# Ordering a self attention's first weights by need, and starting the expert layer's normalisation and weights inside the stage before it

**Profile.** One profiled execution on the slowest core, in us unless ns is written; L12 is line 12 of the kernel. 1 busy time (PEld: TensorE's weight loads), 2 busy tenths in 40 slices (PEclk: granted clock), 3 DMA queues, 4 the chain that ended last, 5 costly groups with the idle time before them and its releaser, 6 DMA issues. The chain is left out here.

```text
span 2405.4 us, 37678 instructions
## 1 busy us (share of the span) xinstructions
PE 2271.8 (94%) x13320; PEld 1902.3 (79%) x13320; DVE 1446.7 (60%) x3266; ACT 1206.1 (50%) x2858; POOL 1169.3 (49%) x1535
## 2 busy tenths in 40 slices
PE   6999999999999999989999999799988889999977
PEld 4888888888888888868888888578867877888856
DVE  5666666666666666666666666632246446666644
ACT  4566666656666666565454444310025336556531
POOL 6666566655666555565344442222056235455432
PEclk9999999999999999999999999899988889999988
DMA  3111111111111001111111110111051011000000
GB/s 107 36 38 38 38 38 38 38 38 38 38 38 34 18 27 47 35 47 62 45 44 44 51 36 0 54 50 39 0 148 45 23 47 31 14 17 14 1 31 36
DMA packets 88590, 94.05 MB, mean 39 GB/s; under 512 B 17776, under 2 KB 65008, under 8 KB 88432
## 3 DMA queue, kind: packets, MB, share of 16 engines
q1 hardware_dynamic: 88432, 91.99, 12.1%
HBM read 85.68 MB, written 6.29 MB: 38 GB/s over the span
## 5 line engine op out<-in xcount | busy, mean ns | idle before, releaser
L540 POOL TENSOR_TENSOR self_probs<-self_probs,self_rsum 128x256 f32<-128x256 f32 x256 | 169.5, 662 | 334.2 <-DVE self_rsum L721 334.2
L192 PE MATMUL quad<-weights_split,hT_hi 128*128 128x512 f32 x768 | 318.9, 415 | 7.1 <-DVE weights_split L815 7.1
L194 PE MATMUL quad<-weights_split,hT_hi 128*128 128x512 f32 x768 | 303.4, 395 | 0.0
L193 PE MATMUL quad<-weights_split,hT_lo 128*128 128x512 f32 x768 | 301.9, 393 | 0.0
L2134 POOL TENSOR_SCALAR latent_probs<-latent_probs,latent_rsum 128x320 f32<-128x320 f32 x128 | 137.6, 1087 | 168.0 <-DVE latent_rsum L2192 168.0
L192 PEld LDWEIGHTS quad<-weights_split,hT_hi 128*128 128x128 f32 x768 | 145.1, 189 | 37.3 <-issue 10.2
L194 PEld LDWEIGHTS quad<-weights_split,hT_hi 128*128 128x128 f32 x768 | 144.7, 188 | 32.8
L706 DVE TENSOR_REDUCE self_top<-quad 128x1 f32<-128x256 f32 x256 | 107.6, 420 | 96.2 <-PE quad L194 92.4
L983 ACT ACTIVATE self_probs<-quad,self_nmax,self_rms_q 128x256 f32<-128x256 f32 x256 | 145.3, 568 | 38.6 <-DVE self_nmax L714 38.5
L193 PEld LDWEIGHTS quad<-weights_split,hT_lo 128*128 128x128 f32 x768 | 145.6, 190 | 20.1
L992 ACT CAST self_probsT_hi<-turns 128x256 fp32r<-128x256 f32 x256 | 95.0, 372 | 96.3 <-PE turns L1196 96.2
(11 more groups left out here) (357 smaller groups left out, 7155.3 us busy)
## 6 DMA issues: line engine op xcount, KB each, us to landing
weights_raw<-in_L_attn_Wq_dram SPq DMA_DIRECT2D x16, 512.0 KB, 3.9
weights_raw<-in_L_attn_Wk_dram SPq DMA_DIRECT2D x16, 512.0 KB, 5.0
weights_raw<-in_L_attn_Wv_dram SPq DMA_DIRECT2D x16, 512.0 KB, 5.9
weights_raw<-in_L_attn_Wo_dram SPq DMA_DIRECT2D x16, 512.0 KB, 6.7
weights_raw<-in_L_xattn_q_dram SPq DMA_DIRECT2D x8, 1024.0 KB, 5.4
context_raw_o<-in_L_xattn_o_dram SPq DMA_DIRECT2D x8, 1024.0 KB, 5.0
experts_raw<-in_L_experts_dram SPq DMA_DIRECT2D x8, 1024.0 KB, 5.1
latent_raw<-in_L_xattn_q_dram SPq DMA_DIRECT2D x4, 768.0 KB, 4.6
```

The source lines that it names most:

```text
L192: pe.matmul(out, a_hi, b_lo, start=start, stop=False)
L193: pe.matmul(out, a_lo, b_hi, start=False, stop=False)
L194: return pe.matmul(out, a_hi, b_hi, start=False, stop=stop)
L540: pool.tensor_tensor(row, row, rsum[:, u % 4:u % 4 + 1].broadcast_to([P, SEQ]), ALU.mult)\
```

**Timings so far.**

| what | value |
|---|---|
| measured time, median of three | 2403.72 us |
| the profiled execution's own time | 2407.96 us |
| its span | 2405.4 us |
| its mean granted clock | 0.97 |
| TensorE busy | 2271.8 us (94%) |
| VectorE busy | 1446.7 us (60%) |
| ScalarE busy | 1206.1 us (50%) |
| GpSimd busy | 1169.3 us (49%) |

**Reference program.**

```python
x = x + _L0_attn_ref(_layernorm(x, axis=-1), ...)      # self attention, 32 heads of 128
x = x + _L0_xattn_ref(_layernorm(x, axis=-1), ctx_4096, ...)  # 32 heads, 8 key/value heads
x = x + _L0_ffn_ref(_layernorm(x, axis=-1), L0_ffn_gate_w, L0_ffn_expert_w)  # 8 experts, the best 2

# _L0_attn_ref
q = (hidden_states @ Wq + bq).reshape(b, n, H, HD)     # k and v alike; q and k RMS-normalised
out = jnp.einsum('bhnm,bmhd->bnhd', attn, v).reshape(b, n, H * HD)
return out @ Wo + bo

# _L0_ffn_ref
logits = jnp.einsum('bsh,he->bse', x, gate_w)
topv, topi = jax.lax.top_k(logits, TOP_K)
w = jax.nn.softmax(topv, axis=-1)
out = jnp.einsum('bsh,eho,bse->bso', x, expert_w, w_e)
```

**Modification.** In self attention, the first group's weights are split in eight pieces: the key and value columns (512) of the four chunks, then the query columns (256) of the four. TensorE waits for one piece ahead of each chunk's product instead of for all ahead of the first. Of the eight additions of the output bias to x, two come ahead of the first keys and six behind the second ones. The norm of tiles 4 to 7 is moved to later places on all engines, and this norm takes its transposes through four PSUM banks instead of two.

At the seam, context attention loads experts 0 and 1 into the shared weight buffers when its own weights are spent, splits expert 0 in its last group's steps, and norms tiles 0 to 3 for the experts in its last steps. The expert block norms only tiles 4 to 7 and multiplies tiles 0 to 3 by expert 0 at its start.

```diff
@@ -134,8 +134,29 @@
         self.wq_ready = sem("wq_ready")
         self.wkv_ready = sem("wkv_ready")
 
+        self.raw_experts = take(self.raw, 0, 8, "p (r k n) -> p r k n", r=2, k=KC)
+        self.experts = [Parts(self.wq.hi[:, i], self.wq.lo[:, i]) for i in range(2)]
+        self.expert_loaded = [sem(f"expert{i}_loaded") for i in range(2)]
+        self.expert_hi_ready = sem("expert_hi_ready")
+        self.expert_ready = sem("expert_ready")
+
     def load_context(self, sp, io):
         sp.dma_start(self.raw_ctx, io["ctxT"].rearrange("(k p) n -> p k n", p=P)).then_inc(self.ctx_loaded, 16)
+
+    def load_expert(self, sp, io, e, par):
+        sp.dma_start(self.raw_experts[:, par, :, :],
+                     io["L0_experts"][ds(e, 1)].rearrange("a (k p) n -> p (a k) n", p=P))\
+            .then_inc(self.expert_loaded[par], 16)
+
+    def high_expert(self, act, k):
+        if k == 0:
+            act.wait_ge(self.expert_loaded[0], 16)
+        act.copy(self.experts[0].hi[:, k, :], self.raw_experts[:, 0, k, :]).then_inc(self.expert_hi_ready, 1)
+
+    def lower_expert(self, pool, k):
+        pool.wait_ge(self.expert_hi_ready, k + 1)
+        pool.tensor_tensor(self.experts[0].lo[:, k, :], self.raw_experts[:, 0, k, :],
+                           self.experts[0].hi[:, k, :].bitcast(F32), ALU.subtract).then_inc(self.expert_ready, 1)
 
     def load_q(self, sp, io, g):
         q_dram = io["L0_xattn_q"].rearrange("(k p) n -> p k n", p=P)
@@ -231,7 +252,7 @@
     def lo(self, dve, i):
         c, chunk = self.c, self.columns(i)
         dve.wait_ge(self.hi_ready, self.n0 + i + 1)
-        dve.tensor_tensor(self.pair.lo[:, :, chunk], self.banks[i % 2][:].rearrange("p (k t) -> p k t", k=KC),
+        dve.tensor_tensor(self.pair.lo[:, :, chunk], self.banks[i % len(self.banks)][:].rearrange("p (k t) -> p k t", k=KC),
                           self.pair.hi[:, :, chunk].bitcast(F32), ALU.subtract).then_inc(self.hT_ready, 1)
 
     def vector(self, dve, after=lambda i: None, tiles=range(TC)):
...
@@ -433,6 +454,7 @@
         outp_free = sem("outp_free")
 
         norm = Norm(core, hT, bo, bo_loaded)
+        norm.banks = [*core.turn, *core.turn, *core.outp, *core.outp]
         core.next_norm = following = Norm(core, hT)
         following.banks = core.score
         following.h_in = tok[:].rearrange("p (a b) n -> p a (b n)", a=2)
...
@@ -601,23 +624,29 @@
                     key_rms(new, 3)
                     normalise(new, 3)
 
-                for i in range(TC):
+                for i in range(CHUNKS):
                     norm.scale(pool, i)
-                    if i == CHUNKS - 1:
-                        pool.wait_ge(bo_loaded, 16)
-                        for done in range(CHUNKS):
-                            norm.add_bias(pool, done)
-                for c in range(CHUNKS):
-                    if c >= 2:
-                        weights_lo(first, 2 * c - 4)
+                pool.wait_ge(bo_loaded, 16)
+                norm.add_bias(pool, 0)
+                norm.add_bias(pool, 1)
+                for i in range(CHUNKS, CHUNKS + 2):
+                    norm.scale(pool, i)
+                key_means(first, 0)
+                key_rms(first, 0)
+                normalise(first, 0)
+                for i in range(CHUNKS + 2, TC):
+                    norm.scale(pool, i)
+                key_means(first, 1)
+                key_rms(first, 1)
+                normalise(first, 1)
+                for i in range(2, TC):
+                    norm.add_bias(pool, i)
+                for c in range(2, CHUNKS):
+                    weights_lo(first, 2 * c - 4)
                     key_means(first, c)
                     key_rms(first, c)
                     normalise(first, c)
-                    if c < 2:
-                        for i in range(2):
-                            norm.add_bias(pool, CHUNKS + 2 * c + i)
-                    else:
-                        weights_lo(first, 2 * c - 3)
+                    weights_lo(first, 2 * c - 3)
                 for h in range(HPG):
                     query_means(first, h)
                     query_rms(first, h)
@@ -810,28 +839,39 @@
 
                 dve.wait_ge(x_loaded[0], 16)
                 norm.vector(dve, tiles=range(CHUNKS))
+                def first_weights_lo(k, cols, done):
+                    dve.wait_ge(w_hi_ready, done)
+                    dve.tensor_tensor(w.lo[:, 0, k, cols], raw[:, k, cols], w.hi[:, 0, k, cols].bitcast(F32), ALU.subtract)\
+                        .then_inc(w_ready, 1)
+
                 for k in range(KC):
-                    dve.wait_ge(w_hi_ready, k + 1)
-                    dve.tensor_tensor(w.lo[:, 0, k, :], raw[:, k, :], w.hi[:, 0, k, :].bitcast(F32), ALU.subtract)\
-                        .then_inc(w_ready, 1)
+                    first_weights_lo(k, slice(W, 3 * W), k + 1)
                 dve.wait_ge(x_loaded[1], 16)
-                for i in range(CHUNKS, TC):
+                for i in range(CHUNKS, CHUNKS + 2):
                     norm.statistics(dve, i)
+                for k in range(KC):
+                    first_weights_lo(k, slice(0, W), KC + k + 1)
+                take_keys(first, 0)
+                values_lo(first, 0)
+                norm.statistics(dve, CHUNKS + 2)
+                key_sums(first, 0)
+                norm.statistics(dve, CHUNKS + 3)
+                take_keys(first, 1)
+                values_lo(first, 1)
+                key_sums(first, 1)
                 dve.wait_ge(gain_loaded, 32)
                 dve.scalar_tensor_tensor(gain[:], gains[:, 0:1], float(P) ** -0.5, gains[:, 1:2],
                                          ALU.mult, ALU.mult).then_inc(gain_ready, 1)
                 dve.wait_ge(gain_ready, 1)
-                for c in range(2):
-                    take_keys(first, c)
-                    values_lo(first, c)
-                    key_sums(first, c)
-                    for i in range(2):
-                        norm.lo(dve, CHUNKS + 2 * c + i)
+                norm.lo(dve, 4)
                 queries_lo(first, 0)
+                norm.lo(dve, 5)
                 keys_lo(first, 0)
                 query_squares(first, 0)
+                norm.lo(dve, 6)
                 queries_lo(first, 1)
                 keys_lo(first, 1)
+                norm.lo(dve, 7)
                 dve.wait_ge(core.bias_added, norm.biased + TC)
                 for c in range(2, CHUNKS):
                     take_keys(first, c)
@@ -1048,25 +1088,29 @@
 
                 norm.scalar(act, tiles=range(CHUNKS))
                 act.wait_ge(raw_loaded, 48)
-                for k in range(KC):
-                    act.copy(w.hi[:, 0, k, :], raw[:, k, :]).then_inc(w_hi_ready, 1)
-                for i in range(CHUNKS, CHUNKS + 2):
-                    norm.normalise(act, i)
-                for c in range(2):
-                    values_hi(first, c)
-                    square_keys(first, c)
-                    for i in range(CHUNKS + 2 * c, CHUNKS + 2 * c + 2):
-                        norm.hi(act, i)
-                        if i + 2 < TC:
-                            norm.normalise(act, i + 2)
-                act.wait_ge(gain_ready, 1)
+                for cols in (slice(W, 3 * W), slice(0, W)):
+                    for k in range(KC):
+                        act.copy(w.hi[:, 0, k, cols], raw[:, k, cols]).then_inc(w_hi_ready, 1)
+                values_hi(first, 0)
+                square_keys(first, 0)
+                norm.normalise(act, 4)
+                norm.normalise(act, 5)
+                values_hi(first, 1)
+                square_keys(first, 1)
                 queries_out(first, 0)
                 queries_hi(first, 0)
+                norm.hi(act, 4)
+                norm.hi(act, 5)
+                norm.normalise(act, 6)
+                norm.normalise(act, 7)
+                act.wait_ge(gain_ready, 1)
                 keys_hi(first, 0)
                 square_queries(first, 0)
+                norm.hi(act, 6)
                 queries_out(first, 1)
                 queries_hi(first, 1)
                 keys_hi(first, 1)
+                norm.hi(act, 7)
                 for c in range(2, CHUNKS):
                     weights_hi(first, 2 * c - 4)
                     values_hi(first, c)
@@ -1127,13 +1171,15 @@
                     n, bank = use(PROJ_USES, what, i, st)
                     out = core.proj[bank]
                     if part == 0:
-                        if what == "kv" and i == 0 and st.half == 0:
-                            pe.wait_ge(w_ready, st.n * (PIECES // HALVES) + KC)
+                        if what == "kv" and i == 0 and st.half == 0 and st.group:
+                            pe.wait_ge(w_ready, st.n * (PIECES // HALVES) + PIECES)
                         if st.group == 0:
                             tiles = st.half * CHUNKS + (i + 1 if what == "kv" else CHUNKS)
                             pe.wait_ge(norm.hT_ready, norm.hT_chunks(tiles))
```

(117 more changed lines are left out.)

**Outcome.** The edit hardly moved the run time (-0.46%).

The changed kernel took 2390.96 us (median of 20 runs, 2386.52 to 2396.29), the kernel before 2401.14 us (20 runs, 2394.30 to 2408.48): ratio 0.9954, 95% interval 0.9946 to 0.9962. By the ratio that is 2401.14 x 0.0046 = 11.0 us, by the interval 9.1 to 13.0 us. The two profiled executions lie 16.1 us apart (spans 2405.4 and 2389.3 us); the one of before took 2407.96 us, near the upper end of its kernel's range, so their spans are not compared, only stretches.

The account below looks back on a forecast made before the run. TensorE, busy for 94% of the span, was taken to bound the kernel, so filling its idle time moves the end equally. Beginning -4.8, seam -10.9, clock -1, added work +2: -14.7 us, so 2389 us, range 2382 to 2397.

Parts of the forecast that it names:

- First product of self attention 4.8 us earlier: Self attention's beginning: with key and value columns first, the first product starts at 17.6 instead of 22.43 us, -4.8 us.
- The 0.95 us taken for the first remainder: Self attention's beginning: VectorE's remainder of 512 columns takes two thirds of the 1.43 us for 768, 0.95 us.
- Bias additions up to 2 us, and as much returned by moved transposes: Self attention's beginning: two more bias additions behind the first keys cost up to 2 us; moved transposes return as much.
- Pause at the seam 10.9 us shorter: Context attention to experts: the first expert product starts at about 1546.3 instead of 1557.18 us, -10.9 us.
- The clock term, -1 us: At the seam: TensorE's clock, low at that point, recovers a little sooner, about -1 us.
- Added work in context attention's last steps +2 us: Context attention's last steps: four tiles' statistics and four subtractions on VectorE, where TensorE already waits 2.94 us, cost +2 us.
- The way to the other side: Both places: norm work and bias additions delay the chains beyond the idle filled; both gains gone, 6 us added, 2410 us.

**Why the prediction was right and where it was wrong.**

The prediction said 2389 us, 14.7 us less than the 2403.72 us it started from, in a range of 2382 to 2397 us. The kernel took 2390.96 us, which is in the range, but measured beside the kernel before the gain was only 11.0 us (9.1 to 13.0). That the time came out within 2 us of the forecast is in part luck: the forecast gain was 3.7 us too large, and the kernel before turned out 2.6 us faster in the longer series (2401.14 us) than the median from which the forecast was subtracted. The prediction gave a chance of 0.63 to a gain over 0.5%; the measured gain is 0.46% (0.38 to 0.54), just below that line.

**The main cause** of the gain is that TensorE no longer stands still for work that could be done earlier, at two places of about equal worth: with the beginning of self attention changed alone the kernel was 5.5 us faster (3.1 to 8.2), with the seam between context attention and the experts changed alone 5.3 us (2.4 to 8.4), and with both 11.0 us. The pause between the last context product and the first expert product went from 13.10 to 2.19 us, and the wait ahead of the first product of self attention from 7.14 to 2.29 us. Part of the shorter pause was paid back ahead of it, so the seam is worth less than the pause.

**First product of self attention 4.8 us earlier: right, with some luck in the size.** It was forecast for 17.6 us and started at 17.61 us, against 22.43 us. No later chunk's weights were waited for. The 0.95 us taken for the first remainder was two thirds of a mean of four; of those four, the two in the middle took 2.0 us each, beside GpSimd's additions, and the first one 0.96 us. The first remainder took 0.88 us here, not the two thirds of 0.96 us.

**Bias additions up to 2 us, and as much returned by moved transposes: the net was right, the parts were too small.** The last bias addition held up VectorE by 2.68 us, and TensorE then waited 3.21 us at 43 us, with the low clock for some 3 us behind it. With two more of the additions done early this wait fell to 1.59 us and the second step began 1.5 us earlier. What was returned is the 2.29 us wait for the last norm tile before the queries, and the low clock behind it, which are gone, as the transposes of that norm now come behind the queries. With the beginning alone the gain was 5.5 us (3.1 to 8.2), where 4.8 us was forecast. Through the steady steps, where TensorE is busy for 399.5 of 400 us, this gain is carried: with the beginning alone TensorE was 6.0 us ahead at the second step and 7.1 us ahead at 1515 us.

**Pause at the seam 10.9 us shorter: right.** It is 13.10 - 2.19 = 10.91 us shorter. The clock term, -1 us, was right as well: from the first expert product to the first gate product it took 14.82 us at full clock against 15.99 us at a granted clock of 0.89.

**Added work in context attention's last steps +2 us: this is the step that failed.** With it the seam was forecast to gain 9.9 us, and changed alone it gained 5.3 us (2.4 to 8.4). The stretch from the last full step to the last context product grew from 22.07 to 27.18 us, 5.1 us. The forecast took VectorE's new work for filling, since TensorE already waited there. But the wait was for VectorE: TensorE stood still until VectorE had divided the exponentials, and the statistics of three tiles, 2.5 us with their aggregation, were put directly ahead of that division. The wait grew from 1.91 to 4.42 us, by just their duration, and the score products behind it ran at the low clock (3.52 us for sixteen, against 2.25 us). With the three statistics moved behind the division the wait was 1.91 us again and the stretch took 23.65 us, 3.5 us less. That this shortens the kernel's time as well is not shown: its ratio to the kernel before, 0.9938 (0.9925 to 0.9951), overlaps that of the changed kernel, 0.9954 (0.9946 to 0.9962).

The other 1.6 us of the 5.1 stay open. The forecast put the sixteen transposes of tiles 0 to 3 on TensorE at nothing. The first eight take 1.91 us; the other eight, 1.20 us, fill a wait for the remainder of the probabilities (1.40 us before, 0.37 us after). But two kernels with the same old seam differed by 2.5 us in this stretch (22.07 and 24.53 us), at granted clocks of 0.85 and 0.72, and 23.65 us lies between them. So the traces do not tell the price of the transposes from that of the clock, and beside the second of these kernels the growth is 2.65 us and not 5.1 us.

**The way to the other side**, that the added work and the bias additions eat up both gains, did occur in kind, but cost 3.2 us at the beginning and up to 5.1 us at the seam against gains of 4.8 and 10.9 us, and the first was made good by what the new order removed.

**What to carry to other kernels.**

Where one engine waits for another that is busy all that time, the waiting engine has room and the one waited for has none: work moved onto the latter must go behind the instruction that ends the wait, not ahead of it. Read for each piece of moved work which engine's instruction is the releaser in the row of the wait, and add its full duration if it lands ahead of that. When a gain is near the spread of the runs, sum stretches between the same two instructions in both traces; the spans of two single executions differed by 16.1 us here where the kernels differ by 11.0 us.

**What the runs showed of the hardware.**

VectorE and GpSimd slowed each other when both worked on tensors in SBUF, each with two inputs from there. A remainder of 128x512 on VectorE took 0.68 us with no bias addition beside it. With four bias additions early instead of two, two of the four remainders ran beside additions and took 1.77 and 1.76 us, and the additions beside them 1.73 us instead of 1.27 us. In the kernel before, the remainders of 128x768 took 0.95 us alone and 2.03 us beside an addition, which itself took 2.03 us. The Trainium skill (GPSIMD Engine Reference, section 1, Specifications) says that GpSimd's SBUF interfaces are shared with VectorE and that VectorE instructions with two SBUF inputs contend for them; the remainders and the additions both have two, and the traces agree.

The granted TensorE clock after a short idle time is not the same from run to run. With the beginning as before, an idle time of 2.29 us was followed by matmuls of 0.63 us and a granted clock of 0.83 in the slice from 30 to 40 us; in another kernel with the same beginning, 2.23 us were followed by matmuls of 0.40 us at 1.00. The second step of self attention began at 58.27 us in the one and at 55.77 us in the other: 0.9 us of the difference stood already ahead of that idle time, where the clock had come back sooner, and 1.6 us came behind it. After 3.21 us the clock was low (slice at 0.83), after 1.59 us in the run with four early additions it stayed full; in context attention it fell after 1.91 us in all three traces that have this wait. The Trainium skill (TensorE: Matmul & The Clock Gate, What's actually happening) says that the array's clock is gated to half or passed in full by how busy TensorE has been; the traces agree: the matmuls here are at 0.63 or 0.39 us, at 1.2 or 2.4 GHz, with only those in transition between. The 6.3 us by which the changed kernel is ahead at the second step in the two traces is therefore partly chance, and the timed 5.5 us (3.1 to 8.2) of the beginning alone are the better number.
